# Two GNN and expert layers on one core: parameter loads, buffer fills and tile masks moved to other places

## The diff under test

The fourteen parameter loads leave the sync queue, where they stood between half tiles 7 and 8, and are issued from ScalarE's queue before its first work. The two fills of the sorting buffers leave the sync queue, where they stood behind half tiles 6 and 18 of pass 1, and are issued by GpSimd: the first when TensorE has done 28 half tiles of pass 0, the second after GpSimd's first four `norm_power`. In VectorE's loop over passes 0 and 1 the mask of the half tile just read, and the squaring of the one two before that, come ahead of the diagonal of a later half tile and of the work on graph rows; the diagonal is done three half tiles ahead instead of four. ScalarE, in pass 0, does the last exponential of a half tile and stores it right behind its inversion; in pass 1 it stores right behind the last exponential. One memset moves up among GpSimd's first steps.

```diff
 sync:
-            sp.wait_ge(consts, 13)
-            for dst, src in params:
-                sp.dma_start(dst, src).then_inc(params_in, 16)
             for u in range(8, 2 * T):
                 load_unit(u)
-                if u in (T + 6, T + 18):
-                    fill((u - T - 6) // 12)
 gpsimd:
             pool.memset(tiny[:, :], TINY).then_inc(consts, 1)
+            pool.memset(Klast, 0.0).then_inc(consts, 1)
             power(CH0[1], CH[1], 1)
...
-            pool.memset(Klast, 0.0).then_inc(consts, 1)
...
                 if g < 2:
-                    pool.wait_ge(filled, 32 * (g + 1))
+                    pool.wait_ge(filled, 16 * 4)
...
+            def fill(i):
+                v = xs_d[i].rearrange("(p s) d -> p (s d)", p=P)
+                z = hT[1][:, :, :].rearrange("p c d -> p (c d)")
+                w = NBLK * SL // BK * BK
+                pool.dma_start(v[:, 0:w].rearrange("p (c d) -> p c d", d=BK),
+                             z.unsqueeze(1).to_broadcast([P, w // BK, BK])).then_inc(filled, 16)
+                pool.dma_start(v[:, w:NBLK * SL], z[:, 0:NBLK * SL - w]).then_inc(filled, 16)
+
+            pool.wait_ge(prod, T - 4)
+            fill(0)
             for q in range(NQ):
                 norm_power(FRONT[0], q)
+            fill(1)
             gate_exp(0)
             send_rows(0)
 vector:
-            for u in range(8, 2 * T):
-                diagonal(u)
-                r = u - 4 - T
+            for u in range(5, 2 * T):
+                if u - 1 in EARLY:
+                    mask(EARLY.index(u - 1))
+                if u - 3 in EARLY:
+                    squared(EARLY.index(u - 3))
+                if u + 3 < 2 * T:
+                    diagonal(u + 3)
+                r = u - T
...
-                if u >= 12 and u - 4 in EARLY:
-                    k = EARLY.index(u - 4)
-                    mask(k)
-                    if k:
-                        squared(k - 1)
-            squared(NE - 1)
             evacuate(1)
 scalar:
             act.wait_ge(consts, 8)
+            for dst, src in params:
+                act.dma_start(dst, src).then_inc(params_in, 16)
+            act.wait_ge(consts, 9)
             act.wait_ge(params_in, 16 * len(params))
...
                 if u in EARLY:
                     k = EARLY.index(u)
                     invert(k)
-                    if k >= 2:
-                        store_sensitivity(k - 2)
-                    if k:
+                    if u < T:
+                        sensitivity(k)
+                        store_sensitivity(k)
+                    elif EARLY[k - 1] >= T:
                         sensitivity(k - 1)
+                        store_sensitivity(k - 1)
             sensitivity(NE - 1)
```

More of the change, by code:

```diff
@@ L359, in results_store @@
                              yb[n % NY][:, :, :]).then_inc(y_sent[n % NY], 16)
[L361 to L367, removed]
             def experts(g):
```

## The program it belongs to

```python
agg = adj @ xn + beta[:, None] * xn                     # xn = layernorm(x)
x = x + (agg / (adj.sum(1) + beta)[:, None]) @ kernel + bias
x = x + experts(layernorm(x), top2 of 8, gelu)
sens = exp(-(1/adj - 1)**2 / (2 * 0.5**2))              # elementwise
x = x + where(adj < 1, sens, 0) @ (layernorm(x) @ W + B)
x = x + experts(layernorm(x), top2 of 8, relu)
```

## The kernel as it stood

| | |
|---|---|
| time, median of 3 runs | 924.88 us (924.71 to 927.72) |
| the profiled execution: own time, span | 924.62 us, 922.9 us |
| TensorE matmul busy | 722.6 us (78%) |
| VectorE, ScalarE, GpSimd busy | 521.9, 497.2, 387.8 us |
| share of the last-ending chain: TensorE, GpSimd, VectorE, ScalarE, transfers | 40%, 14%, 11%, 9%, 9% |
| moved by hardware queue q1 (the sync engine's) | 163.40 MB |
| passes 0 and 1 of TensorE end at | 282 us |

### Its profile

How to read it: one execution, slowest core, us unless ns; L and a number is a source line. 1 busy time by engine, 2 the same in 40 slices (tenths; PEclk the granted TensorE clock), 3 DMA queues, 4 the chain that set the end, 5 groups by cost and what they waited for, 6 DMA issues and landing times.

```text
span 922.9 us, 10064 instructions
## 1 busy us (share of the span) xinstructions
PE 722.6 (78%) x2720; PEld 430.7 (47%) x2720; DVE 521.9 (57%) x1050; ACT 497.2 (54%) x481; POOL 387.8 (42%) x311
## 2 busy tenths in 40 slices
PE   6899996579998882599869999789898888269700
PEld 2344443334446872488334444344343687158600
DVE  5344456348734450267779898899976345015411
ACT  0046655626854551145699898989799344023200
POOL 3100000014881057744869700130588205775275
PEclk9999998679999996699979999989999899669955
DMA  9699999576574454486856978647821255447622
GB/s 356 257 424 419 426 420 424 239 276 220 179 268 139 138 171 141 119 223 191 320 172 212 323 249 276 214 143 250 302 74 37 88 164 170 132 122 231 213 63 74
DMA packets 86663, 204.42 MB, mean 222 GB/s; under 512 B 13779, under 2 KB 61650, under 8 KB 70226
## 3 DMA queue, kind: packets, MB, share of 16 engines
q1 hardware_dynamic: 63586, 163.40, 50.1%
q10 hardware_dynamic: 14832, 23.60, 7.3%
q0 software_dynamic: 8192, 16.79, 5.7%
HBM read 163.63 MB, written 40.11 MB: 221 GB/s over the span
## 4 chain that ended last, share of the span: by engine, by line
PE 40%; POOL 14%; DVE 11%; issue 11%; ACT 9%; DMA 9%; SPq 5%; POOLq 1%; ACTq 0%; DVEq 0%
PE bank L1159 24%; POOL AG L487 8%; PE bank L1262 6%; POOL xs_d L471 5%; PE bank L1274 4%; ACT slot L1010 3%; DVE slot L581 3%; DMA xb<-xs_d 3%; ACT slot L1012 3%; ACT slot L1024 2%; DMA slot<-in_adj_t 2%; DVE slot L586 2%; SPq L399 2%; PE bank L1243 2%; PE bank L1210 2%
## 5 line engine op out<-in xcount | busy, mean ns | idle before, releaser
L1159 PE MATMUL bank<-slot,XS 128*128 128x512 f32 x1024 | 468.6, 616 | 21.3 <-DVE slot L569 9.2
L1159 PEld LDWEIGHTS bank<-slot,XS 128*128 128x128 f32 x1024 | 199.7, 199 | 266.2 <-issue 238.8
L1010 ACT ACTIVATE slot<-slot,tiny 128x2048 f32<-128x2048 f32 x64 | 127.6, 1994 | 149.1 <-DVE slot L581 149.1
L471 POOL DMA_INDIRECT xs_d<-XNR,sli x128 | 167.1, 1305 | 66.1 <-issue 45.7
L487 POOL DMA_INDIRECT AG<-ys_d,sli x128 | 160.6, 1255 | 69.4 <-issue 37.4
L581 DVE SCALAR_TENSOR_TENSOR slot<-slot 128x2048 f32<-128x2048 f32 x64 | 146.2, 2285 | 74.9 <-PE bank L1159 71.7
L430 POOL TENSOR_TENSOR rs<-ve,nhalf 128x4 f32<-128x4 f32 (+1 forms) x29 | 45.8, 1579 | 304.3 <-DVE ve L537 304.2
L586 DVE SCALAR_TENSOR_TENSOR slot<-slot 128x2048 f32<-128x2048 f32 x64 | 146.3, 2286 | 24.7 <-ACT slot L1012 24.7
L1038 ACT ACTIVATE hT<-bank,b1s 128x256 f32<-128x256 f32 x184 | 77.1, 470 | 152.7 <-PE bank L1262 152.7
L1024 ACT ACTIVATE slot<-slot,minus 128x2048 f32<-128x2048 f32 x64 | 127.2, 1987 | 0.9 <-DVE slot L586 0.9
L1012 ACT ACTIVATE slot<-slot 128x2048 f32<-128x2048 f32 x64 | 122.3, 1911 | 2.0
(11 more groups left out here) (102 smaller groups left out, 349.1 us busy)
## 6 DMA issues: line engine op xcount, KB each, us to landing
slot<-in_adj_t SPq DMA_DIRECT2D x104, 1024.0 KB, 6.1
xb<-xs_d ACTq DMA_DIRECT2D x92, 128.0 KB, 3.3
ys_d<-yb SPq DMA_DIRECT2D x92, 128.0 KB
sens_d<-slot ACTq DMA_DIRECT2D x11, 1024.0 KB, 9.3
slot<-sens_d SPq DMA_DIRECT2D x11, 1024.0 KB, 4.8
w1x<-in_w1a SPq DMA_DIRECT2D x46, 128.0 KB, 3.2
w1x<-in_w1b SPq DMA_DIRECT2D x46, 128.0 KB, 2.7
xs_d<-hT SPq DMA_DIRECT2D x2, 2816.0 KB, 15.4
```

Source lines behind the costliest of these rows:

```text
L471: pool.indirect_dma_start(out=xs_d[g % 2], out_offset=bass.IndirectOffsetOnAxis(ap=sli[g][:, k, j:j + 1], axis=0), in_=XNR[:, j, :], in_of ...
L1010: nc.scalar.activation(v, v, ACT.Ln, bias=tiny[:, :]).then_inc(logged, 1)
L1159: ins = nc.tensor.matmul(bank[:, 4 * (p % 2) + b, :], XS[:, t, :], slots[s][:, b * BK:(b + 1) * BK], start=i == 0, stop=i == T - 1)
```

## A guess before measuring

TensorE was taken to set the end through the first two passes (282 us), so removed stops count: 2.1 + 1.8 + 1.1 = 5.0 us, perhaps slightly more through the clock, giving 919.5 us, range 914 to 923 us.

## On the chip

Run time went up by 3.1%.

The changed kernel takes 953.77 us (median of 4 runs, 951.48 to 957.62) against 925.3 us before (4 runs): a ratio of 1.031, 95% interval 1.027 to 1.035. It is 28.5 us slower; the forecast was 5 us faster.

What follows compares the result with a forecast made beforehand.

Steps and rivals of the forecast that it cites:

- a sum of 5.0 us of stops: Passes 0 and 1 on TensorE: stops of 2.1, 1.8 and 1.1 us removed, perhaps a little more through the clock.
- TensorE's 2.10 us wait for the ninth half tile: First pass: TensorE waits for a half tile sent after the fourteen parameter transfers; moving these removes 2.1 us.
- The 1.78 us stop at the start of pass 1: Second pass: TensorE waits for VectorE's add of first graph rows; squaring one step earlier removes 1.8 us.
- the next stop, 7.25 us: Second pass: only VectorE's 1.06 us wait for a fill-delayed half tile goes, 1.1 us; mask and squaring stay before the add.
- the 6.67 us stop behind ScalarE: Second pass: TensorE's stop hangs on ScalarE behind a mask of the same kind; claimed to stay.
- The earlier lead in loading: First pass: half tiles loading earlier gains nothing by itself, since TensorE is then busy to 132 us.
- The way to slower that was named: Fills on GpSimd, up to 37 us each; at twice that, sends from 218 us and the end slip some 20 us, to 940.

## Afterwards

### Why the prediction was wrong

The forecast was 919.5 us, from a sum of 5.0 us of stops that would go; the measured change was 28.5 us slower. The main cause is the move of the parameter loads to ScalarE's queue: done alone in the kernel before, it gave 954.41 us against 924.69 us.

- **The step that failed: on ScalarE's queue the parameters no longer stand ahead of a half tile, so TensorE's 2.10 us wait for the ninth half tile goes.** That wait did go. But the step took it that a transfer issued earlier, on a queue of its own, lands earlier; it did not ask when the last parameter would land, nor who waits for it. It landed at 73 us instead of 38 us. VectorE waits for it in program order ahead of a diagonal that TensorE needs: it sat 39.52 us, and TensorE stopped 29.91 us. Two of the transfers, of 127 rows each, ran on one DMA engine, which took one 512-byte row of theirs for each 8 KB row of a half tile: 33 rows in 10 us, where alone a row took 0.023 us. With those two cut into 112 and 15 rows each, and nothing else altered, the changed kernel took 923.36 us. Whether a later wait on VectorE alone would have taken the loss away was not tried; TensorE first multiplies by the parameters behind the first half tile of pass 1, at 127.7 us in the kernel before. With the half tiles held back until the parameters were in, an issue that had taken 39.25 us took 7.42 us.
- The trace of before held the warning. In 30 to 32 us, while the parameters passed on the sync queue, the DMA engines were busy 7.1% of the time: about one engine of sixteen at work. The prediction took the parameters' 19 us on the sync queue, with one issue held 11.14 us, as a delay that the move takes out of the half tiles' way; it did not see transfers which one engine carried alone and which would share that engine's turns once loads ran beside them.
- **The 1.78 us stop at the start of pass 1, for VectorE's add of graph rows, goes, since a squaring moves ahead by one step.** VectorE's part held. But ScalarE's new order, which the forecast did not price, puts the last exponential of the same half tile, which first waits 2.36 us for VectorE's squaring, and its store ahead of ScalarE's copy of the accumulated rows, and TensorE now stops 1.91 us for that copy. A term of 1.8 us came to nothing.
- **Of the next stop, 7.25 us behind a mask, a squaring and a late half tile, 1.1 us go; the 6.67 us stop behind ScalarE stays.** They became 5.84 and 7.19 us, 1.4 us less and 0.5 us more, so the sizes were about right. The reason was in part another: done three half tiles ahead instead of four, the diagonal that had waited 1.06 us for the late half tile now runs behind the add (at 175.81 us, the add at 173.44 us), and its own 0.35 us went with the wait.
- **The earlier lead in loading is worth nothing by itself.** This is doubtful at least. With the parameters back on the sync queue, and so no lead, the rest of the change took 932.78 us, 8 us above the kernel before, with a stop of 5.49 us that began with a half tile's late landing; with the 127 rows split, where the lead is there, the time was 923.36 us and that landing was not late. By the traces the earlier stores and the earlier fill held the half tiles back in about equal parts (1.2 and 0.9 MB more than before by 122 us, and 2.2 MB less on the queue of the half tiles); neither was put back alone.
- **The 2.10 us themselves** were hardly won even where the parameters came in time: with the 127 rows split, the stop at 32 us, 1.08 us before, was 1.88 us, and the granted clock over 32 to 45 us was 0.87 instead of 1.00, so the first half tile of pass 1 was done at 128.4 us against 127.9 us. With a stop of 1.93 us for ScalarE's copy there too, nothing of the sum is left: a ratio to the kernel before of 0.9999 (0.997 to 1.002).
- **The way to slower that was named, long fills on GpSimd holding back the row sends,** did not come about: GpSimd was done issuing the first fill in 1.32 + 0.61 us and the second in 1.13 + 0.59 us, and the sends began 29.2 us later than before, as late as TensorE was. The price named for it, 37 us for twelve sends of up to 2.98 us, should have been 36 us.

### What to carry to other kernels

Before a transfer is moved to another queue, work out when it lands beside the traffic that will then run at the same time, and find who waits for it in program order. A DMA share near 1/16 while something is being moved (7.1% here) was the mark of a transfer that one DMA engine carries; such a transfer (here 127 rows) was cheap while nothing else moved, 0.023 us a row, and slow beside large rows, 0.30 us a row, and cutting it into row counts that spread over the engines (112 + 15) took the loss away. When a reordering takes a stop from one engine, read the other engines' new orders for the same result: TensorE's 1.78 us stop for VectorE went, and one of 1.91 us for ScalarE came.

### What was not expected of the hardware

With the 127 rows split into 112 and 15, the two queues took turns whatever the size of the rows: 557 of the sync queue and 557 of ScalarE's in 10 us, 4.08 MB against 0.01 MB. A small row here cost its queue the wait for one large row, about 0.29 us on each engine (10 us x 16 / 557). The Trainium skill, page DMA: Bandwidth & Descriptors, section "Queues, rings and completion order", says that a DMA engine goes round its queues packet by packet, and that a packet typically has 9 to 17 descriptors; the turns agree, but the traces speak for one row of each queue per turn: with the 127 rows whole, ScalarE's rows passed singly, 1 to 3 in each of six stretches of 0.6 us.

Issuing itself was held up: in the changed kernel the issue of the second 127-row transfer took 16.29 us and the issue behind it 39.25 us, where most took 0.45 us, so that the parameters behind them were held up as well; with the 127 rows split none took over 2.17 us.
